# A transformer layer on 8 cores: products of ones ahead of the tokens, a new order in the entry, an earlier stack read, and up weights split in pieces

**Profile.** The page is one execution under the profiler, slowest core; times in us unless marked ns, Lnnn a source line. Parts: engine busy times, 40 slices in busy tenths (PEclk is TensorE's granted clock), DMA queues, the critical chain, the costliest instruction groups (busy, mean ns, idle before and its releaser), DMA issues.

```text
span 219.9 us, 7986 instructions; the slowest of 8 cores (213.4 to 219.9 us)
## 1 busy us (share of the span) xinstructions
PE 185.2 (84%) x3377; PEld 129.0 (59%) x3377; DVE 156.0 (71%) x386; ACT 150.2 (68%) x260; POOL 102.2 (46%) x112
## 2 busy tenths in 40 slices
PE   0188698889879975999999999789587899999995
PEld 0065332344337742767776677566355579999994
DVE  0874459998677881979899889936656076778673
ACT  2236699999777991898777676568575756555561
POOL 8930046699994848805500240946977004300000
PEclk9999999999988997999999999999999999999999
DMA  6700644706622539553756524535663300000000
GB/s 181 193 1 0 107 48 84 73 0 165 170 50 76 136 90 205 151 121 104 177 143 166 173 76 129 163 86 164 188 194 106 91 4 0 4 3 12 4 0 12
DMA packets 17427, 21.16 MB, mean 96 GB/s; under 512 B 3504, under 2 KB 11184, under 8 KB 16944
## 3 DMA queue, kind: packets, MB, share of 16 engines
q1 hardware_dynamic: 17248, 20.19, 37.5%
q10 hardware_dynamic: 144, 0.47, 0.8%
HBM read 14.69 MB, written 4.39 MB: 87 GB/s over the span
## 4 chain that ended last, share of the span: by engine, by line
PE 48%; DVE 13%; DMA 10%; ACT 9%; POOL 8%; issue 8%; SPq 2%; DVEq 0%; ACTq 0%; POOLq 0%
PE psO L1462 9%; PE psM L1545 7%; PE psS L1531 6%; PE psS L1374 6%; DVE mx L978 5%; DMA pst<-p_parts 4%; PE psS L1417 4%; DMA p_parts<-pp 3%; POOL prob L555 3%; POOL pp L564 3%; PE psS L1310 2%; DMA xs<-x 2%; PE psM L1326 2%; PE psM L1279 2%; ACT xn L788 2%
## 5 line engine op out<-in xcount | busy, mean ns | idle before, releaser
L788 ACT ACTIVATE xn<-psS 128x1024 f32<-128x1024 f32 x64 | 65.4, 1024 | 26.4 <-PE psS L1374 25.3
L978 DVE TENSOR_REDUCE mx<-psM 128x1 f32<-128x512 f32 x92 | 58.9, 685 | 12.1 <-PE psM L1326 11.2
L1326 PE MATMUL psM<-kst,qb 64*128 64x512 f16 x114 | 42.5, 392 | 3.8 <-DVE mx L965 1.7
L1462 PE MATMUL psO<-xn,V 128*17 128x128 f32 x1024 | 42.3, 281 | 2.2 <-issue 2.2
L1417 PE MATMUL psS<-qb,kst 64*128 64x128 f16 x512 | 36.4, 220 | 0.2 <-ACT qb L772 0.2
L1374 PE MATMUL psS<-acur,pst 48*128 48x64 f16 x768 | 30.9, 193 | 4.5 <-issue 3.9
L1374 PEld LDWEIGHTS psS<-acur,pst 48*128 48x128 f16 x768 | 21.3, 96 | 15.5 <-issue 13.2
L1462 PEld LDWEIGHTS psO<-xn,V 128*17 128x17 f32 x1024 | 23.1, 98 | 11.6 <-issue 5.7
L1417 PEld LDWEIGHTS psS<-qb,kst 64*128 64x128 f16 x512 | 24.6, 96 | 0.5 <-ACT qb L772 0.3
L841 ACT ACTIVATE G<-psS,b1s 128x128 f32<-128x128 f32 x43 | 15.5, 368 | 10.8 <-PE psS L1531 6.1
L1170 DVE SCALAR_TENSOR_TENSOR hid<-psS,b1s,G 128x128 f32<-128x128 f32 x43 | 14.6, 348 | 11.3 <-ACT G L841 10.4
(11 more groups left out here) (208 smaller groups left out, 322.2 us busy)
## 6 DMA issues: line engine op xcount, KB each, us to landing
p_parts<-pp SPq DMA_DIRECT2D x7, 512.0 KB, 4.5
pst<-p_parts SPq DMA_DIRECT2D x10, 256.0 KB, 3.5
xs<-w SPq DMA_DIRECT2D x8, 256.0 KB, 3.4
xT<-w SPq DMA_DIRECT2D x8, 256.0 KB, 4.1
pst<-w SPq DMA_DIRECT2D x4, 512.0 KB, 4.6
pst<-p_parts SPq DMA_DIRECT2D x14, 128.0 KB, 2.9
kst<-pst SPq DMA_DIRECT2D x12, 128.0 KB, 4.5
xs<-x SPq DMA_DIRECT2D x4, 256.0 KB, 5.9
```

Of the source, the lines that this page charges most:

```text
L788: nc.scalar.activation(ET[:, k % 2, :], psS[:, k % 2, :], ACT.Exp).then_inc(s["exps"], 1)
L978: nc.vector.reduce_max(mx[:, job.m:job.m + 1], max_banks[job.bank], AX_X).then_inc(s["mxused"], 1)
L1326: nc.tensor.matmul(out, qb[side, n, gr].rearrange("p z i -> p (z i)"), kst[side, gr, cols(c)], start=True, stop=True).then_inc(s["mxs"], 1)
L1462: ins = nc.tensor.matmul(psO[32 * r:32 * r + VW, a * P:(a + 1) * P], V[:, j, at, :], ET[:, k % 2, at * P:(at + 1) * P], start=j == 0 and a ...
```

**Old kernel.**

| What | Value |
|---|---|
| Time, median of 2 runs | 223.93 us (223.39 to 224.47) |
| The profiled execution's own time | 221.73 us |
| Its span, slowest core (core 0) | 219.9 us |
| Spans of the other cores | 213.4 to 217.7 us |
| Mean granted TensorE clock, core 0 | 0.984 |
| Busy on core 0: TensorE, VectorE, ScalarE, GpSimd | 185.2, 156.0, 150.2, 102.2 us |

**Computes.**

```python
x = x + attn(layernorm(x))          # x is 1 x 2048 x 128, float32
x = x + ffn(layernorm(x))

# attn: 16 heads of 8; q, k, v = x @ W.T + b
scores = q k^T / sqrt(8)
logits = li[:, i] + lj[:, j] + rel_b            # 3 relations, li and lj are x @ rel_W halves
bias   = softmax(logits) @ logical_bias.T       # for every pair i, j and every head
scores = scores + sigmoid(x @ gate_W.T + gate_b) * bias
out    = softmax(scores) v @ Wo.T + bo

# ffn: 8 experts, top 2 by a router (128 -> 64, layernorm, gelu, 64 -> 8, softmax)
y_e = (x1 * gelu(x2)) @ W2[e] + b2[e], with x1, x2 = split(x @ W1[e] + b1[e])   # 128 -> 2 x 512 -> 128
out = sum over the chosen experts of their weight times y_e
```

**Modification.**

- TensorE multiplies a tile of ones in four groups (16, 9, 3 and 2 products of 128 columns), from the moment the tile is set; groups after the first wait for statistics and the first root.
- The own queries go from banks 1 and 2 to banks 5 and 6 and behind the first logits; the relation terms on VectorE, the gates' exponentials and the first relation exponentials on ScalarE, and the queries on GpSimd take new places in their engines' orders.
- The sync queue reads unit 1's stack (0, 0) right after unit 0's has landed, without a pause between its two parts; before, it was read behind the first quarter of (0, 1).
- The up weights are scaled and split in four pieces of 256 columns in place of one of 1024.
- Router sigmoid and weights of tile 0 come at step 62 in place of 60.

```diff
+W1_PIECES = 4
+W1_PIECE = 256
...
-        OWN_QUERIES = (1, 2)
+        OWN_QUERIES = (5, 6)
...
-                def read_stack(t, c, w, written, cols=WHOLE, landed="st_in"):
+                def read_stack(t, c, w, written, cols=WHOLE, landed="st_in", paced=True):
...
-                        if cols == WHOLE:
+                        if cols == WHOLE and paced:
...
-                        sp.wait_ge(s["w_lo"], e - 1)
+                        sp.wait_ge(s["w_lo"], W1_PIECES * (e - 1))
...
-                parts_made(0, 1, QUARTERS[0])
                 for half in range(HALVES):
                     sp.wait_ge(s[f"k_in{half}"], K_INS)
                 stack_landed(0, 0, 0)
+                read_stack(0, 0, 1, 1, paced=False)
+                parts_made(0, 1, QUARTERS[0])
                 write_parts(0, 1, 0, QUARTERS[0])
                 read_stack(0, 1, 0, 2, QUARTERS[0])
                 stack_landed(0, 1, 0)
-                read_stack(0, 0, 1, 1)
+                stack_landed(0, 0, 1)
                 parts_made(0, 1, QUARTERS[1])
                 write_parts(0, 1, 0, QUARTERS[1])
-                stack_landed(0, 0, 1)
...
-                pool.wait_ge(s["qud"], GROUPS)
-                queries(0)
...
+                pool.wait_ge(s["qud"], GROUPS)
+                queries(0)
...
-                    nc.gpsimd.tensor_scalar(raw, raw, WSCALE, 1.0, ALU.mult, ALU.mult).then_inc(s["w_sc"], 1)
-                    pool.wait_ge(s["w_sc"], e + 1)
-                    nc.gpsimd.tensor_copy(w1p[:, e, 0, :], raw).then_inc(s["w_hi"], 1)
-                    pool.wait_ge(s["w_hi"], e + 1)
-                    nc.gpsimd.tensor_tensor(w1p[:, e, 1, :], raw, w1p[:, e, 0, :], ALU.subtract).then_inc(s["w_lo"], 1)
+                    pieces = [slice(i * W1_PIECE, (i + 1) * W1_PIECE) for i in range(W1_PIECES)]
+                    for here in pieces:
+                        nc.gpsimd.tensor_scalar(raw[:, here], raw[:, here], WSCALE, 1.0, ALU.mult, ALU.mult).then_inc(s["w_sc"], 1)
+                    for i, here in enumerate(pieces):
+                        pool.wait_ge(s["w_sc"], W1_PIECES * e + i + 1)
+                        nc.gpsimd.tensor_copy(w1p[:, e, 0, here], raw[:, here]).then_inc(s["w_hi"], 1)
+                    for i, here in enumerate(pieces):
+                        pool.wait_ge(s["w_hi"], W1_PIECES * e + i + 1)
+                        nc.gpsimd.tensor_tensor(w1p[:, e, 1, here], raw[:, here], w1p[:, e, 0, here],
+                                                ALU.subtract).then_inc(s["w_lo"], 1)
...
+                high_keys(0)
                 tokens(1)
-                high_keys(0)
                 normalize(2)
                 root(3)
-                normalize(3)
-                high_keys(1)
-                tokens(2)
-                high_queries()
                 act.wait_ge(s["nat"], 3)
                 nc.scalar.activation(gates[:, :], gates[:, :], ACT.Exp, scale=-1.0).then_inc(s["gexp"], 1)
                 act.wait_ge(s["gexp"], 1)
                 nc.scalar.activation(gates[:, :], gates[:, :], ACT.Ln, bias=1.0).then_inc(s["gexp"], 1)
                 act.wait_ge(s["gexp"], 2)
                 nc.scalar.activation(gates[:, :], gates[:, :], ACT.Exp, scale=-1.0).then_inc(s["gexp"], 1)
+                high_keys(1)
+                tokens(2)
+                normalize(3)
                 relation_exps(0, 0)
+                high_queries()
...
+                def relation_terms():
+                    dve.wait_ge(s["w_small"], 4)
+                    nc.vector.scalar_tensor_tensor(dL[:, 2, :], dL[:, 0, :], 0.0, dL[:, 1, :], ALU.max, ALU.max).then_inc(s["w_top"], 1)
+                    dve.wait_ge(s["nat_ps"], 1)
+                    dve.wait_ge(s["w_nat"], 3)
+                    nat = banks[NATURAL][:, 0:QT * (2 + H)].rearrange("p (t n) -> p t n", t=QT)
+                    nc.vector.tensor_tensor(alpha[:, :, :], nat[:, :, 0:2],
+                                            drb[:, :].rearrange("p (a n) -> p a n", a=1).to_broadcast([P, QT, 2]),
+                                            ALU.add).then_inc(s["nat"], 1)
+                    nc.vector.tensor_tensor(gate, nat[:, :, 2:],
+                                            C("gateb").rearrange("p (a n) -> p a n", a=1).to_broadcast([P, QT, H]),
+                                            ALU.add).then_inc(s["nat"], 1)
+                    nat2 = banks[NATURAL][:, P:P + UNITS * HPS].rearrange("p (n h) -> p n h", n=UNITS)
+                    nc.vector.tensor_tensor(gate2, nat2,
+                                            C("gateb2").rearrange("p (a n) -> p a n", a=1).to_broadcast([P, UNITS, HPS]),
+                                            ALU.add).then_inc(s["nat"], 1)
+                    dve.wait_ge(s["nat"], 1)
+
+                    nc.vector.tensor_scalar(turn[:, :, 0:2], alpha[:, :, :], -1.0, None, ALU.mult).then_inc(s["turn"], 1)
+                    nc.vector.tensor_tensor(turn[:, :, 2], alpha[:, :, 1], alpha[:, :, 0], ALU.subtract).then_inc(s["turn"], 1)
+                    nc.vector.tensor_tensor(turn[:, :, 3], alpha[:, :, 0], alpha[:, :, 1], ALU.subtract).then_inc(s["turn"], 1)
+
                 for c in range(FC):
                     if c + 1 < FC:
                         tiles = statistics(c + 1)
                     if c == 3:
+                        relation_terms()
...
-                dve.wait_ge(s["w_small"], 4)
...
-                pe.wait_ge(s["first"], 16)
+                pe.wait_ge(s["w_small"], 1)
+
+                def spin(times):
+
+                    for _ in range(times):
+                        nc.tensor.matmul(banks[BUSY_BANK][:, 0:P], ones[:, :], ones[:, :], start=True, stop=True)
...
+                        pe.wait_ge(s["kl"], gr // 2 + 1)
                         nc.tensor.matmul(banks[OWN_QUERIES[gr // 2]][:, gr % 2 * OWN:(gr % 2 + 1) * OWN], wqs[:, gr, :],
                                          xT[:, 0:OWN], start=True, stop=True).then_inc(s["q_ps"], 1)
 
                 def logits(c, r):
 
                     row = 3 * c + r
-                    if row in OWN_QUERIES:
-                        pe.wait_ge(s["qud"], 2 * OWN_QUERIES.index(row) + 2)
...
-                        pe.wait_ge(s["w_lo"], e + 1)
+                        pe.wait_ge(s["w_lo"], W1_PIECES * (e + 1))
...
+                spin(SPIN[0])
+                pe.wait_ge(s["bn"], 2 * CT)
+                spin(SPIN[1])
+                pe.wait_ge(s["rs"], ROOT_STEPS - 1)
+                spin(SPIN[2])
+                pe.wait_ge(s["first"], 16)
                 tokens(0)
+                spin(SPIN[3])
                 keys(0)
                 natural()
                 tokens(1)
+                pe.wait_ge(s["w_rel"], 3)
+                logits(0, 0)
                 keys(1)
+                tokens(2)
+                for r in range(1, 3):
+                    logits(0, r)
                 own_queries()
-                tokens(2)
-                pe.wait_ge(s["w_rel"], 3)
-                for r in range(3):
-                    logits(0, r)
...
-            "after_gelu": 54, "transpose_hidden": 57, "copy_hidden": 57, "router_logits": 58, "rank": 58, "sigmoid": 60,
-            "weigh": 60}
+            "after_gelu": 54, "transpose_hidden": 57, "copy_hidden": 57, "router_logits": 58, "rank": 58, "sigmoid": 62,
+            "weigh": 62}
...
+SPIN = (16, 9, 3, 2)
```

**Predicted.** It took one chain through VectorE, TensorE and ScalarE to bound the kernel until the first scores, ScalarE having no slack after. 223.9 - 4.5 - 1.2 = 218.2 us, rounded to 218.4 for contention; range 215.4 to 221.4 us.

**Effect.** New time over old: 0.9523, so faster.

The kernel after the change took 212.62 us (median of 11 runs) against 222.66 us before (median of 10); the ratio of the two is 0.9523, 95% interval 0.947 to 0.9576. Some executions of both kernels were disturbed; the ratio leaves them out.

The account below looks back on a forecast made before the run.

Parts of the forecast that it names:

- the head of the kernel: Chain before the first scores: fast TensorE and new order start the exponentials earlier; 4.5 us counted in all.
- the late quarter of unit 0's stack: Sync queue, held by unit 1's paced read, wrote finished parts late; the earlier read gives back about 1.2 us.
- off the path: nothing: Splitting the up weights adds small GpSimd instructions off the path, so no time was counted for it.
- the two estimates: Before the first exponentials: fast TensorE products save 3 to 4 us, moving own-query products and query copies 3 us.
- way to no gain: At the start: TensorE stays slow during the ones, tokens come 4.8 us later, about 224.5 us; no separate chance given.

**Why the prediction was wrong.**

**The direction and two of the three places were right; the size was half.** The forecast had 5.5 us in two terms, the head of the kernel and the late quarter of unit 0's stack. Measured were 10.6 us. The main cause of the outcome is that three gains add up, each near 3 us, and the forecast had nothing for the second and less than half of the third: TensorE's fast start by the products of ones, with the new order (3.5 us by the start of the steps, 62.7 to 59.2 us, means of cores), the up weights in pieces (3.0 us: the kernel before with that split alone took 0.9865 of its time, interval 0.9775 to 0.9956), and the earlier read of unit 1's stack (2.7 us: with the read put back the changed kernel took 0.9645 of the old time, interval 0.9553 to 0.9737, in place of 0.9523). They sum to 9.2 us; 1.1 us of the rest is in steps 12 to 47. How far the three are independent isn't shown: without the ones the changed kernel lost 5.6 us, more than the whole gain at its head, in part because GpSimd's weight work held two of its cores behind the steps.

**The step that failed outright: splitting the up weights is "off the path: nothing".** GpSimd's weight work itself was off the path, and GpSimd even got busier, from 102.2 to 112.6 us. What it did to VectorE was on the path. In the kernel before, a VectorE product of 128x64 took 2.04 us where its twin took 0.23 us, and ended with the 2.22 us GpSimd instruction that ran beside it. With pieces of 512 columns the longest of the router's small instructions took 1.09 to 1.21 us, with 256 columns 0.60 to 0.74 us on all cores but one: it follows the size of GpSimd's instruction in most cases. Not in all: in the run without the ones one router instruction of 8 columns was held for 7.82 us, through 16 pieces of 256 columns that GpSimd issued back to back. The router of the first tile is a chain of 23 such small instructions from step 48 on, its products stand in TensorE's program order among the scores, and so those steps took 22.9 us before, 20.4 us with the split alone and 19.9 us with the whole change. They didn't get shorter because the weights were ready sooner: with the split alone GpSimd's last weight instruction ended 2.6 us later than before. A part of the same gain may have a second source: with the whole change but undivided weights the stretch was 21.4 us on the first four cores, against 23.8 us before (20.6 to 26.5 us from core to core). The router weights moved to step 62 may be that source, but no run moved them alone, and this stays open. The Trainium skill, page "SBUF — State Buffer", section "Who interferes with whom", states that a VectorE instruction with two SBUF inputs contends with a GpSimd instruction that reads SBUF, and that the port pair they share is an exclusive lock; the 2.04 us beside GpSimd's 2.22 us agree. This wait has no row among the waits of the profile: it lies inside VectorE's busy time, which fell from 156.0 to 149.1 us on the slowest core and from 153.2 to 150.2 us in the mean, with the same number of instructions.

**The late quarter was mis-sized: 1.2 us counted, 2.6 to 2.7 measured.** The queue's hold was read rightly but on one core (1.2 us; the mean was 0.77 and fell to 0.19). Left out were two things. The late write took 2.93 in place of 3.82 us from its issue to the read that waits for it, and 3.55 us with the read put back; that it shared the DMA engines with less is the likely reason. And TensorE's idle time, 3.13 us in the mean before and 1.15 us after, had cost more than itself: before, all 8 cores show a granted clock of 0.5 (1.2 GHz) for some time from about step 12 on, after the change 2 of 8. On cores where the clock didn't fall, TensorE's restart to the end of step 12's exponential took 2.78 us; where it fell at once 4.02 us, and the next three steps took up to 7.1 in place of 5.8 us. The page "TensorE: Matmul & The Clock Gate" of the Trainium skill, section "HAM oscillation — how this bites in real kernels", tells of a kernel that was slowed in the same way after each wait for DMA; the trace of the kernel before agrees, with the lower clock on all 8 cores behind waits of 2.28 to 3.88 us.

**The head was right in mechanism and 1 us too large: 4.5 us counted, 3.5 measured.** The products of ones did make TensorE fast (the first key product 1.12 in place of 2.07 us), and with the order they brought the first relation exponential 7.6 us forward, more than the 6 to 7 us that the two estimates summed to. But 4.1 us of it were given back before the first step. Query copies of 2 us now stand behind that exponential and not ahead of it, ScalarE and VectorE are again full from 40 us on (9.75 and 9.64 of 10 us), and on 4 of 8 cores TensorE, after a wait of 2 us for ScalarE's token copies, fell to the lower clock between 25 and 37 us, and their first step ended 1.8 us later than that of the other four. How much of the 4.1 us each of these took isn't shown. That the two parts don't add was not foreseen: the ones alone moved the start of the steps by 3.0 us, the order alone by 1.6, both by 3.5. The forecast's way to no gain, TensorE not fast by the end of the ones, didn't happen.

**What to carry to other kernels.**

An engine that is off the critical path can still hold another by the length of its single instructions: look for small instructions of one shape whose durations differ by a factor, see what ran beside the long ones, and cut that in pieces. Pieces issued back to back can still hold one small instruction through many of them (7.82 us in one case here), so read that too. A wait of TensorE can cost its own length and then the slow products after it, so a gain that shortens such a wait can be worth more than the wait. Work brought forward at the head of a kernel is worth only what the next full engine passes on: read that engine's busy share before adding the gains.

**What the runs showed of the hardware.**

- The column of the granted clock reads 1.00 over the first 20 us of the kernel before, though its key product took 2.07 us, twice the 1.02 us of later ones. At the very start the durations tell the clock, and the column doesn't: its first record on the slowest core is at 23.6 us.
- TensorE made fast at the head can fall again behind a wait: a granted clock of 0.5 at some time between 20 and 40 us on 4 of 8 cores with the change and on 4 with the ones alone, and on none before and none with the change but without the ones. The waits ahead, 1.95 to 2.12 us, are on all 8 cores of both, so they don't settle it alone, and in the kernel before with the split alone one core fell too, at 38.7 us.
- A VectorE instruction of one SBUF tensor and a scalar (L1085 before, with the lines of the kernel before, 1.04 us against 0.20 us for its counterpart after) waits for GpSimd too, not only those with two tensors.
- A VectorE instruction can be held through many GpSimd instructions in a row: in the changed kernel without the ones L1154, 128x8, took 7.82 us on core 7, from the first to the last of 16 GpSimd instructions, and 1.34 us on core 5 of the changed kernel beside four.
